# The f16 upper half of x: ScalarE's cast or a rounding DMA from GpSimd's queue

**Trace summary.** The page is one execution under the profiler, slowest core; times in us unless marked ns, Lnnn a source line. Parts: engine busy times, 40 slices in busy tenths (PEclk is TensorE's granted clock), DMA queues, the critical chain, the costliest instruction groups (busy, mean ns, idle before and its releaser), DMA issues.

```text
span 4000.8 us, 65640 instructions
## 1 busy us (share of the span) xinstructions
PE 3806.2 (95%) x22348; PEld 2274.3 (57%) x22348; DVE 3518.9 (88%) x4714; ACT 3597.6 (90%) x5827; POOL 2549.2 (64%) x1812
## 2 busy tenths in 40 slices
PE   4899999999999999999999999999999999999998
PEld 2555555555565555655556555555655555555554
DVE  5899989899898988989889898998989889898996
ACT  4889999899998999999999998999989999998885
POOL 2456666666666666666666666666666666666763
PEclk8999999999999999999999999999999999999999
DMA  3212333333333333333333232333323333332222
GB/s 134 59 48 79 111 96 111 100 106 111 96 111 101 106 106 101 111 101 106 101 106 111 96 111 96 111 106 101 111 96 107 104 103 114 97 109 76 74 75 121
DMA packets 111291, 401.85 MB, mean 100 GB/s; under 512 B 13232, under 2 KB 14320, under 8 KB 110704
## 3 DMA queue, kind: packets, MB, share of 16 engines
q1 hardware_dynamic: 110960, 397.66, 30.5%
HBM read 263.39 MB, written 134.22 MB: 99 GB/s over the span
## 4 chain that ended last, share of the span: by engine, by line
PE 69%; ACT 14%; DVE 8%; issue 5%; POOL 2%; DMA 1%; SPq 0%; ACTq 0%; POOLq 0%; DVEq 0%
PE psA L686 31%; PE psBO L732 17%; PE psL L741 9%; ACT tprod L425 4%; DVE accB L929 4%; DVE accS L941 3%; PE psBO L710 2%; PE psBO L712 2%; PE psBO L711 2%; ACT xh L398 2%; ACT tprod L474 2%; PE psBO L721 1%; ACT XS L462 1%; PE psBO L722 1%; PE psBO L723 1%
## 5 line engine op out<-in xcount | busy, mean ns | idle before, releaser
L686 PE MATMUL psA<-hi,wa 128*128 128x288 f16 (+4 forms) x9792 | 1951.5, 282 | 0.8 <-DVE wtmp L911 0.8
L929 DVE SCALAR_TENSOR_TENSOR accB<-xh,vectors,accB 128x1024 f32<-128x1024 f32 x1280 | 1643.6, 1284 | 0.0
L1102 POOL TENSOR_TENSOR tsum<-tsum,tprod 128x1024 f32<-128x1024 f32 x512 | 1209.8, 2363 | 393.8 <-ACT tprod L425 393.5
L941 DVE SCALAR_TENSOR_TENSOR accS<-side,vectors,accS 128x448 f32<-128x448 f32 x2048 | 1403.8, 685 | 22.4 <-ACT accS L434 13.2
L686 PE MATMUL psA<-lo,wa 128*128 128x288 f16 (+5 forms) x4896 | 1330.6, 281 | 0.0
L686 PEld LDWEIGHTS psA<-hi,wa 128*128 128x128 f16 x9792 | 931.4, 98 | 340.3 <-issue 68.9
L732 PE MATMUL psBO<-wm,woutt 128*128 128x512 f32 x2048 | 963.5, 593 | 2.9 <-DVE X L951 2.1
L1106 POOL TENSOR_TENSOR X<-X,zt 128x512 f32<-128x512 f32 x480 | 610.8, 1273 | 485.8 <-DVE accB L929 408.7
L1094 POOL TENSOR_TENSOR lo<-X,hi 128x1024 f16<-128x1024 f32 x256 | 546.8, 2136 | 405.0 <-ACT hi L383 403.6
L732 PEld LDWEIGHTS psBO<-wm,woutt 128*128 128x128 f32 x2048 | 386.5, 190 | 483.0 <-issue 481.9
L425 ACT ACTIVATE tprod<-xh,vectors 128x1024 f32<-128x1024 f32 x512 | 584.0, 1141 | 21.0 <-POOL tsum L1102 18.3
(11 more groups left out here) (166 smaller groups left out, 3582.7 us busy)
## 6 DMA issues: line engine op xcount, KB each, us to landing
X<-in_x_dram SPq DMA_DIRECT2D x256, 512.0 KB, 3.5
out_dram<-X SPq DMA_DIRECT2D x256, 512.0 KB, 2.6
XS<-in_x_dram SPq DMA_DIRECT2D x240, 512.0 KB, 3.5
X<-in_w_t_dram SPq DMA_DIRECT2D x2, 1152.0 KB, 17.7
w1t<-in_w_t_dram SPq DMA_DIRECT2D x1, 256.0 KB, 2.7
wint<-in_w_in_t_dram SPq DMA_DIRECT2D x1, 128.0 KB, 2.3
woutt<-in_w_out_t_dram SPq DMA_DIRECT2D x1, 128.0 KB, 2.6
wm<-in_cos_m_dram SPq DMA_DIRECT2D x1, 64.0 KB, 4.3
```

The lines of the kernel that those rows point to most:

```text
L686: last = mm(o[:, r:r + q, 0:cols], w, src[:, at:at + q, SIDE + dx - 1:SIDE + dx - 1 + cols], start=(tap == ORDER[0] and w is wh and src is ...
L929: V.scalar_tensor_tensor(out=rows_of(accB[:]), in0=xh[:, 8 * j + dy:8 * j + dy + 8, dx:dx + W], scalar=kk[i % 2][:, TAPS + k:TAPS + k + 1] ...
L941: V.scalar_tensor_tensor(out=side_out(), in0=side[:, 8 * j + dy:8 * j + dy + 8, dx:dx + SIDE], scalar=kk[i % 2][:, k:k + 1], in1=side_out( ...
L1102: P.tensor_tensor(tsum[:], tsum[:], tprod[:], ALU.add).then_inc(s_ta, 1)
```

**Old kernel.**

- median of 3 runs: 4001.52 us (3999.41 to 4002.96)
- profiled execution, its own time: 4002.64 us
- span of its profile: 4000.8 us
- TensorE busy: 3806.2 us (95%)
- ScalarE busy: 3597.6 us (90%)
- VectorE busy: 3518.9 us (88%)
- GpSimd busy: 2549.2 us (64%)
- busy share of the 16 DMA engines, SyncE's queue: 30.5%
- moved by DMA: 401.85 MB
- granted TensorE clock, mean: 0.984 of full speed

**Reference program.**

```python
x = x + _L0_conv_ref(_gn(x), ...)   # group norm, 1x1 conv to 256 channels, 3x3 depthwise conv
                                    # with kernels made per sample, mish, 1x1 conv back to 128
x = x + _L1_conv_ref(_gn(x), ...)   # group norm, FFT mixing over the channels, relu
```

**Modification.**

`hi` of strip n is now written by a DMA that GpSimd issues, which reads the strip of x (f32) from memory a second time and rounds it to f16 on the way. It is issued at the end of GpSimd's slot n - 3, where strip n - 1 ... n - 3 are still in use in the ring, and the subtraction that makes `lo` of the same strip stands near the start of GpSimd's slot n - 2. The subtraction now waits for this DMA and for the load of the strip itself. ScalarE's cast is gone.

```diff
--- before.py
+++ after.py
@@ -136,7 +136,7 @@
         s_out = [sem(f"s_out{j}") for j in range(4)]
         s_zero = sem("s_zero")
         s_valid = sem("s_valid")
-        s_hi = sem("s_hi")
+        s_hi = [sem(f"s_hi{j}") for j in range(4)]
         s_lo = sem("s_lo")
         s_xm = sem("s_xm")
         s_xe = sem("s_xe")
@@ -370,18 +370,6 @@
                     dst = ring[:, RING + 1 if j == 0 else 0, 1:(1 + W if pw == PW else pw)]
                     act(dst, src, ACT.Identity, bias=bias)
 
-            def cast(n):
-                if n < STRIPS:
-                    eng.wait_ge(s_first[n], 16)
-                else:
-                    eng.wait_ge(s_xin[n % 4], 16 * (n // 4 - 3))
-                if n >= 3:
-                    eng.wait_ge(s_cv, 2 * (n - 3) + 1)
-                if n >= 4:
-                    eng.wait_ge(s_xm, 3 * (n - 4) + 3)
-                j = n % 4
-                act(hi[:, 8 * j:8 * j + 8, :], rows_of(strip(n)), ACT.Copy).then_inc(s_hi, 1)
-
             def evacuate(n, t, bank=None):
                 eng.wait_ge(s_xm, 3 * n + t + 1)
                 i, j = n // STRIPS, n % 4
@@ -494,8 +482,6 @@
             act(cl[:], small_bank(0)[:, C:C + 1], ACT.Copy, scale=1.0 / C).then_inc(s_j, 1)
             eng.wait_ge(s_j, 2)
             eng.wait_ge(s_zero, 5)
-            cast(0)
-            cast(1)
             stats_group("x", 0, small_bank(0))
             stats_rstd("x", 0)
             pooled_out(0, small_bank(0))
@@ -529,8 +515,6 @@
                     hidden_out(b + 1, small_bank(1))
                 if s == 14 and b < B - 1:
                     bias_out(b + 1, small_bank(1))
-                if n + 2 < N:
-                    cast(n + 2)
                 if s == 12 and b < B - 1:
                     stats_rstd("x", b + 1)
                 if s == 2 and b >= 1:
@@ -1088,9 +1072,24 @@
                 P.tensor_scalar(lpt[:, i % 2, :], lt[:], st["1"]["r"][:, 0:1], None, ALU.mult).then_inc(s_lpt, 1)
 
 
+            def high(n):
+
+                b, s, j = n // STRIPS, n % STRIPS, n % 4
+                if n >= 3:
+                    eng.wait_ge(s_cv, 2 * (n - 3) + 1)
+                if n >= 4:
+                    eng.wait_ge(s_xm, 3 * (n - 4) + 3)
+                    eng.wait_ge(s_lo, n - 3)
+                eng.dma_start(hi[:, 8 * j:8 * j + 8, :].rearrange("p r c -> p (r c)"),
+                              x[b, :, s * SP:(s + 1) * SP]).then_inc(s_hi[j], 16)
+
             def cast(n):
                 j = n % 4
-                eng.wait_ge(s_hi, n + 1)
+                eng.wait_ge(s_hi[j], 16 * (n // 4 + 1))
+                if n < STRIPS:
+                    eng.wait_ge(s_first[n], 16)
+                else:
+                    eng.wait_ge(s_xin[n % 4], 16 * (n // 4 - 3))
                 P.tensor_tensor(lo[:, 8 * j:8 * j + 8, :], rows_of(strip(n)), hi[:, 8 * j:8 * j + 8, :],
                                 ALU.subtract).then_inc(s_lo, 1)
 
@@ -1108,6 +1107,9 @@
 
             eng.wait_ge(s_const, 16 * len(consts))
             eng.wait_ge(s_zero, 5)
+            high(0)
+            high(1)
+            high(2)
             cast(0)
             cast(1)
             variance("x", 0, s_px)
@@ -1151,6 +1153,8 @@
                 if n + 1 < N:
                     for k in range(2, EXTRA + 1):
                         tap_add(n + 1, k)
+                if n + 3 < N:
+                    high(n + 3)
                 if b < B - 1:
                     if s == 11:
                         variance("x", b + 1, s_px)
```

**After the run.** The kernel now needs 1.2% less time.

The changed kernel takes 3951.26 us (median of 4 runs, 3946.59 to 3955.57) against 4000.66 us of the kernel before in the same runs. The ratio is 0.9876, 95% interval 0.9859 to 0.9893: it is 49.4 us, 1.2%, faster.

The account below looks back on a forecast made before the run. The prediction took TensorE to bound most strips and ScalarE's queue those building the next sample's weights. From 4001.5 us it took off 40 us for the removed cast, giving 3962 us, range 3915 to 4060.

Parts of the forecast that it names:

- the ordinary strips: Strips that build no weights: TensorE works almost without gaps, ScalarE's cast is off the path, so removing it buys nothing.
- five strips per sample: Strips building the next sample's weights, paced by ScalarE's queue: at most 1.04 us each, 78 us over 15 samples.
- The half: Of the 78 us at most, half counted because VectorE and TensorE are close behind: 40 us, or 1.0%.
- The landing fits: Rounding DMA in an ordinary strip: estimated to land 5 us after issue, with 6.6 us allowed before TensorE waits.
- GpSimd's issue: GpSimd's time to issue the DMA: estimated 1 us, falling into 2.54 us idle before its next addition.
- The way to the other side: DMA lands 7.6 us or more after issue, TensorE waits 1 us in 256 strips: about 4220 us; chance of slower 0.30.
- room on the DMA engines: Another 134 MB of reading raises the DMA load by a third from 30%, which still leaves room.

Follow-up runs that it names:

- the two other kernels with the cast: Kernel before with ScalarE's cast moved ahead of two small evacuations, 3988.59 us; kernel before with rounding DMAs added into a tile nobody reads, 4007.06 us.

**Why the prediction was right.**

**The main cause.** The change is faster since it takes about one microsecond per strip out of ScalarE's queue, which sets the pace in a few of the 16 strips of a sample. (A strip runs here from VectorE's first tap of it to its first tap of the next; means are over samples 1 to 14.) With the same cast written to an unused tile, and the upper half still coming by DMA, the kernel took 4017.94 us, against 4003.46 us of the kernel before beside it: no gain at all. With the old cast in place and 0.80 us per strip saved in another ScalarE operation (a sum of squares that leaves out 31 of 32 values) it took 3956.76 us, a gain of 46.7 us, close to the 49.4 us of the change, which also pays 4 us at the start.

**Nothing gained in the ordinary strips.** The prediction said that TensorE bounds them, and it held exactly: strips 4 to 11 of a sample take 14.15 to 14.20 us before and 14.15 to 14.21 us after, with TensorE busy all the time.

**The size of the gain.** The prediction took five strips per sample, at most 1.04 us each, and half of that for what VectorE and TensorE leave: 40 us. Measured were 46.3 us in samples 1 to 14, 6.4 in the first and 0.9 in the last, less 4.1 at the start. The half was a guess (VectorE and TensorE are close behind) and somewhat low, and the strips were not quite the right ones. The prediction put all of them where the next sample's weights are built, strips 11 to 15; these gave 29.4 us in samples 1 to 14, so part of the nearness to 40 is luck. Strip 2, which holds work of the second norm and builds no weights, gave the most, 15.3 us or 1.09 each time; strips 12 and 13 gave 0.94 us, strip 15 0.53, strip 11 nothing, and strip 14 lost 0.31. In the kernel before, strip 2 holds 6.3 us per sample of ScalarE's part of the chain, which the prediction overlooked. Strips 2 and 12 are bound by ScalarE because each holds three loads of its function tables, 1.28 us each. So nearly the whole cast comes back there: before, ScalarE was busy 17.73 of the 18.05 us of such a strip, TensorE 15.27. Between its neighbours the cast held ScalarE's queue for 0.94 us. Most of the rest is a head start: in the sample read, ScalarE begins its evacuations 0.28 us ahead of VectorE's first tap of strip 2 before, and 0.46 us ahead after.

Strips 13 and 15 are different. ScalarE idles 3.4 and 2.5 us in them, waiting for TensorE and VectorE, yet between these waits it runs back to back, and the chain of waits goes through it: 6.6 us of ScalarE in strip 13 before, none after, where TensorE alone holds the chain. Part of strip 13's gain, some 0.35 us, goes with TensorE's clock (last section).

**The landing fits.** The prediction allowed the DMA 6.6 us from issue to landing and estimated 5 us; it took 4.4. GpSimd's issue was estimated at 1 us and took 0.58, in a stretch in which GpSimd sat idle. The Trainium skill, "DMA: Bandwidth & Descriptors", section "Anatomy of one DMA — SWDGE (gpsimd) path", fits 2.0 us plus the bytes at 436 GB/s to a DMA of GpSimd's queue. An estimate from that page for the 512 KB read is 3.2 us; the trace has 4.4, with conversion and other traffic beside it, and the measurement decides.

**The way to the other side was real.** The prediction said that a landing past the slack would be paid in every strip. With each DMA issued about 4 us later the kernel took 4465.56 us, 11.6% more than before: the lower half was ready 4.3 us later in the ordinary strips (mean), of which 2.4 us was slack, and those strips grew by 1.9 to 2.2 us.

**What it left out.** It spoke of room on the DMA engines and counted nothing for the start, where there is none: the first norm needs the whole first sample, and three more reads among those loads delayed it by 4 us. With the DMAs added to the kernel before, to a tile that nobody reads, the first strip started 3.4 us later and the steady strips were no longer.

**What to carry to other kernels.**

An engine that is busy 90% of the time may set the pace in 4 of 16 strips and in none of the others, so read a saved operation's worth strip by strip. Where the engine's queue is full it is about the operation's length; here these are the two strips that hold table loads, busy 17.7 of 18.0 and 17.0 of 17.5 us. Where the engine isn't full, look at whether the chain of waits runs through its back-to-back stretches: strip 13 gained 0.94 us though ScalarE idled 3.4 us in it. Once the pipeline runs, a DMA that replaces an engine's work is free as long as it is issued at the end of the earlier slot, into idle time, and the engine that waits for it has other work, or was idle anyway, until it lands; the same DMA issued one step later cost 514 us, some ten times what the change had won.

**What the runs showed of the hardware.**

- The granted clock of TensorE falls to 0.50 for 3.4 us at a time (6.8 twice) at the end of strips 2 and 12, up to 2.3 us into the strip behind, and nowhere else in samples 1 to 14. These are the strips in which TensorE is idle most: 3.0 and 2.3 us on average before, 2.4 and 1.8 after, no single gap over 2.1 us. In strip 15 it is idle 1.0 and 1.1 us and no fall follows. The sum of the falls was 71.7 us before, 41.0 us after, 41.0 us with the time saved in the other ScalarE operation, and 78.5 us with the cast put back. In the two other kernels with the cast it was 64.8 and 58.0, though strips 2 and 12 were as long as before, so some of the difference is chance. Part of the gain is likely clock. Before, strip 13 takes 17.0 us in samples where the clock stayed up and 17.7 to 18.3 where it fell (19.3 once); after, 16.4 and 17.5 (the last of the 14 samples left out, 16.2 and 16.0). Rarer falls explain the 0.16 us that strip 3 gained, and some 0.35 of the 0.94 us of strip 13: about 7 of the 46 us. This split is worked out from the records of the clock and was not tried by itself.
- Strip 2 of one sample before, in the stretches ahead of, in and after such a fall (stretch in us, its length, busy us of PE, PEld, DVE, ACT and POOL, granted TensorE clock, DMA share, GB/s):

```profile
1795.00:1800.00 5.00, 5.00 (x25) 2.61 (x22) 3.96 (x8) 4.87 (x11) 3.58 (x5) 1.00 0.36 105
1812.80:1816.20 3.40, 3.40 (x15) 1.93 (x13) 0.52 (x1) 2.77 (x6) 2.35 (x1) 0.50 0.30 80
1816.30:1830.00 13.70, 13.70 (x85) 8.35 (x84) 11.60 (x17) 13.22 (x21) 9.30 (x5) 1.00 0.31 99
```

- The 256 rounding DMAs of 512 KB read and 256 KB written moved at 11.7% of the DMA engines' time beside 29.0% of the other queue, and the plain loads landed no later than before (3.3 us against 3.5).
